# Unrolled attention steps, reordered, with value and output projections in three fp32r passes

**Profile.** One profiled execution on the slowest core, in us unless ns is written; L12 is line 12 of the kernel. 1 busy time (PEld: TensorE's weight loads), 2 busy tenths in 40 slices (PEclk: granted clock), 3 DMA queues, 4 the chain that ended last, 5 costly groups with the idle time before them and its releaser, 6 DMA issues.

```text
span 1100.4 us, 32519 instructions
## 1 busy us (share of the span) xinstructions
PE 970.2 (88%) x11444; PEld 883.9 (80%) x11445; DVE 643.7 (58%) x1949; ACT 590.7 (54%) x1564; POOL 360.5 (33%) x599
## 2 busy tenths in 40 slices
PE   5999999899898998999975599999999999999970
PEld 4788888788686877888763599999999999999960
DVE  2567667576565665776764354646464656465436
ACT  2555555455454554555642455656665656565634
POOL 0224444244344343444433123222322222322223
PEclk9999999899898998999985699999999999999985
DMA  6111331111111111110031225242524252522237
GB/s 227 31 36 40 115 102 49 40 45 59 31 59 41 50 41 50 41 50 31 26 106 32 57 48 131 42 124 38 136 41 117 50 134 38 134 39 40 48 38 305
DMA packets 55823, 78.70 MB, mean 72 GB/s; under 512 B 5616, under 2 KB 44784, under 8 KB 55472
## 3 DMA queue, kind: packets, MB, share of 16 engines
q1 hardware_dynamic: 39984, 57.45, 16.6%
q0 software_dynamic: 13536, 18.16, 9.8%
q10 hardware_dynamic: 2208, 1.73, 0.6%
HBM read 51.04 MB, written 28.66 MB: 72 GB/s over the span
## 4 chain that ended last, share of the span: by engine, by line
PE 76%; ACT 10%; issue 6%; DVE 4%; DMA 1%; ACTq 1%; POOL 1%; DVEq 0%; POOLq 0%; SPq 0%
PE bank L684 17%; PE bank L695 15%; PE bank L420 6%; PE bank L442 5%; PE bank L457 4%; PE bank L531 3%; PE bank L557 3%; PE bank L602 3%; PE bank L432 3%; PE bank L510 3%; PE bank L482 3%; ACT q_own L738 2%; PE bank L477 2%; ACT h_f L887 2%; ACT qkT L736 1%
## 5 line engine op out<-in xcount | busy, mean ns | idle before, releaser
L881 ACT ACTIVATE h_hi<-bank,bfc_s 128x256 fp32r<-128x256 f32 x288 | 140.0, 486 | 175.9 <-PE bank L684 175.8
L1282 POOL DMA_INDIRECT residual_sum<-y_w,meta_i x72 | 117.6, 1633 | 343.7 <-DVE y_w L1158 332.7
L1134 DVE TENSOR_TENSOR h_lo<-h_f,h_hi 128x256 fp32r<-128x256 f32 x288 | 122.7, 426 | 178.8 <-ACT h_f L887 176.6
L684 PE MATMUL bank<-xs_hi,w_hi 128*128 128x256 f32 x576 | 167.5, 291 | 16.0 <-DVE xs_lo L1116 8.9
L684 PE MATMUL bank<-xs_lo,w_hi 128*128 128x256 f32 x576 | 163.6, 284 | 0.0
L695 PE MATMUL bank<-w_hi,h_lo 128*128 128x256 f32 x576 | 162.6, 282 | 0.0
L695 PE MATMUL bank<-w_hi,h_hi 128*128 128x256 f32 x576 | 162.4, 282 | 0.0
L684 PE MATMUL bank<-xs_hi,w_lo 128*128 128x256 f32 x576 | 162.1, 281 | 0.0
L695 PE MATMUL bank<-w_lo,h_hi 128*128 128x256 f32 x576 | 161.1, 280 | 0.0
L887 ACT ACTIVATE h_f<-bank,bfc_s 128x256 f32<-128x256 f32 x288 | 139.9, 486 | 0.0
L684 PEld LDWEIGHTS bank<-xs_hi,w_hi 128*128 128x128 f32 x576 | 109.5, 190 | 19.1 <-issue 19.1
(11 more groups left out here) (163 smaller groups left out, 2017.5 us busy)
## 6 DMA issues: line engine op xcount, KB each, us to landing
rows<-sent_rows SPq DMA_DIRECT2D x37, 258.0 KB
xcT<-in_turned SPq DMA_DIRECT2D x32, 256.0 KB, 3.3
w_raw<-in_w_fc SPq DMA_DIRECT2D x8, 1024.0 KB, 6.6
w_raw<-in_w_proj SPq DMA_DIRECT2D x8, 1024.0 KB, 10.4
x_t<-in_x SPq DMA_DIRECT2D x32, 128.0 KB, 2.6
residual_sum<-x_row SPq DMA_DIRECT2D x32, 128.0 KB, 2.6
last_in<-residual_sum SPq DMA_DIRECT2D x8, 512.0 KB, 7.4
result<-last_out SPq DMA_DIRECT2D x8, 512.0 KB, 2.7
```

The costliest lines, as they stand in the source:

```text
L684: last = mm(ps_h[j % 4][:, 0:SLOT], w[:, at:at + P], v[:, k, :], start=(n == 0), stop=(n == 3 * NCH - 1))
L881: A(h_hi[j % 4][:, :], ps_h[j % 4][:, 0:SLOT], ACT.Gelu_apprx_tanh, bias=bias)
L1134: V.tensor_tensor(h_lo[j % 4][:, :], h_f[j % 2][:, :], h_hi[j % 4][:, :].bitcast(f32), ALU.subtract).then_inc(s["h_split"], 1)
L1282: G.indirect_dma_start(total, bass.IndirectOffsetOnAxis(meta_i[:, half:half + 1], 0), y_w[:, half, :], None, compute_op=ALU.add)\
```

**Old kernel.**

| | before |
|---|---|
| median of 3 runs | 1100.36 us (1100.25 to 1101.39) |
| profiled execution, its time / its span | 1102.18 us / 1100.4 us |
| TensorE (PE) busy, whole span | 970.2 us, 88% |
| VectorE (DVE) / ScalarE (ACT) / GpSimd (POOL) busy | 643.7 / 590.7 / 360.5 us |
| chain that ended last, by engine | PE 76%, ACT 10%, issue 6%, DVE 4% |
| PE busy, 300 to 500 us (attention) | 185.02 of 200 us, granted clock 0.97 |
| PE busy, 620 to 1070 us (experts) | 430.34 of 450 us, granted clock 0.99 |

**Reference program.**

```python
# retention: qkv = x @ W_qkv, 16 heads, decay mask, group norm   (value part: x @ W_qkv[:, 2C:])
# cross attention:
q = split(querys, Wq); k = split(keys, Wk); v = split(values, Wv)      # x @ W.T
weights = softmax(where(causal, q @ k.T * scale, -inf))
out = (weights @ v).reshape(B, T, D) @ Wo.T + bo
# mixture of experts: two of 8 experts by router, gelu between two projections
x = _layernorm(x + retention(x))
x = _layernorm(x + cross_attention(x, ctx, ctx))
x = _layernorm(x + experts(x))
```

**Patch.** The hardware loop is gone: all steps -1 to 35 are written out on every engine. On TensorE `att_values` moves ahead of `prep_qk`; on ScalarE `o_out` moves ahead of `qk_out` and `x2_again` to the end of the step. Both value projections and the output projection become three fp32r products (high by high, high by low, low by high). Their operands are split by new stages: `xc_high` (ScalarE, 128x512 copy per step), `xc_low` (VectorE, 128x512 subtraction), and `attT_low` (VectorE, 128x256 subtraction, placed between the second and the third `ret_decay`); `att_back_out` writes the high part. The weights are split once: `wv_hi`, `wv_lo` before the first step, `wo_hi` and `wo_lo` in the first two.

```diff
-        def steps(eng, step, between=None):
-
-            step(0, -1)
+        def steps(step, between=None):
+
+            step(-1)
             if between:
                 between()
-            for k in range(LEAD):
-                step(0, k)
-            with eng.Fori(LEAD // ROUND, B // ROUND - 1) as loop:
-                for k in range(ROUND):
-                    step(loop, k)
-            for k in range(B - ROUND, B + DRAIN):
-                step(0, k)
+            for k in range(B + DRAIN):
+                step(k)
...
             def prep_v(c):
                 pe.wait_ge(s["qk_out"], c.n + 1)
+                pe.wait_ge(s["xc_low"], c.n + 1)
                 if first(c, 1):
-                    pe.wait_ge(s["got_wv"], 32)
-                for i, w in enumerate((wvr_s, wva_s)):
+                    pe.wait_ge(s["wv_low"], 1)
+                for i in range(2):
                     for k in range(NCH):
-                        last = mm(ps_prep[:, i * C:(i + 1) * C], xcT[c.r][:, i, k, :], w[:, k, :],
-                                  start=(k == 0), stop=(k == NCH - 1))
+                        for n, (v, w) in enumerate(((xc_hi, wv_hi), (xc_hi, wv_lo), (xc_lo, wv_hi))):
+                            last = mm(ps_prep[:, i * C:(i + 1) * C], v[:, i, k, :], w[:, i, k, :],
+                                      start=(k == 0 and n == 0), stop=(k == NCH - 1 and n == 2))
                 last.then_inc(s["prep_v"], 1)
...
             def att_proj(c):
-                pe.wait_ge(s["att_back_out"], c.n + 1)
+                pe.wait_ge(s["attT_low"], c.n + 1)
+                if first(c, 1):
+                    pe.wait_ge(s["wo_low"], 1)
                 for k in range(NCH):
-                    last = mm(ps_f[:, 0:C], attT[:, k, :], wo_s[:, k, :], start=(k == 0), stop=(k == NCH - 1))
+                    for n, (v, w) in enumerate(((attT_hi, wo_hi), (attT_hi, wo_lo), (attT_lo, wo_hi))):
+                        last = mm(ps_f[:, 0:C], v[:, k, :], w[:, k, :], start=(k == 0 and n == 0),
+                                  stop=(k == NCH - 1 and n == 2))
                 last.then_inc(s["att_proj"], 1)
...
+                run(max_scores, At(k - 1))
+                run(att_values, At(k - 2))
+                run(prep_qk, At(k + 1))
+                run(logits, At(k - 3))
+                run(max_turn, At(k - 1))
+                run(o_turn, At(k - 2))
...
+            def xc_high(c):
+
+                act.wait_ge(s_turned[c.r], 16 * (c.g + 1))
+                if not first(c, 1):
+                    act.wait_ge(s["prep_v"], c.n)
+                A(xc_hi[:, :, :, :].rearrange("p a k t -> p (a k t)"),
+                  xcT[c.r][:, :, :, :].rearrange("p a k t -> p (a k t)"), ACT.Copy).then_inc(s["xc_high"], 1)
...
                 for r in range(2, NT):
-                    run(att_exp, At(loop, k - 2), r)
-                run(kx_out, At(loop, k + 1))
-                run(x2_T_out, At(loop, k - 3))
-                run(gap_exp, At(loop, k - 4))
-                run(qk_out, At(loop, k + 1))
-                run(x2_again, At(loop, k - 3))
-                run(o_out, At(loop, k - 2))
-                run(max_hi_out, At(loop, k - 1))
-                run(max_out, At(loop, k - 1))
-                if isinstance(loop, int) and k == 0:
+                    run(att_exp, At(k - 2), r)
+                run(xc_high, At(k + 1))
+                run(kx_out, At(k + 1))
+                run(x2_T_out, At(k - 3))
+                run(gap_exp, At(k - 4))
+                run(o_out, At(k - 2))
+                run(qk_out, At(k + 1))
+                run(max_hi_out, At(k - 1))
+                run(max_out, At(k - 1))
+                run(x2_again, At(k - 3))
+                if k == 0:
...
+            def xc_low(c):
+                flat = "p a k t -> p (a k t)"
+                dve.wait_ge(s["xc_high"], c.n + 1)
+                V.tensor_tensor(xc_lo[:, :, :, :].rearrange(flat), xcT[c.r][:, :, :, :].rearrange(flat),
+                                xc_hi[:, :, :, :].bitcast(f32).rearrange(flat), ALU.subtract).then_inc(s["xc_low"], 1)
+
+            def attT_low(c):
+                dve.wait_ge(s["att_back_out"], c.n + 1)
+                V.tensor_tensor(attT_lo[:, :, :].rearrange("p k t -> p (k t)"), ps_f[:, 0:C],
+                                attT_hi[:, :, :].bitcast(f32).rearrange("p k t -> p (k t)"), ALU.subtract)\
+                    .then_inc(s["attT_low"], 1)
+
...
+                for r in range(2):
+                    run(ret_decay, At(k), r)
+                run(attT_low, At(k - 3))
+                for r in range(2, NT):
+                    run(ret_decay, At(k), r)
+                run(ln2_stats, At(k - 3))
+                run(pick, At(k - 4))
+                run(ln2_norm, At(k - 3))
+                run(put, At(k - 4))
+                run(gn_moments, At(k))
+                run(gn_centre, At(k))
+                run(xc_low, At(k + 1))
+                run(ln1_stats, At(k))
```

More of the change, by code:

```diff
@@ L34, with __init__ @@
 class At:
[L37 to L41, removed]
+    def __init__(self, n):
+        self.n, self.r, self.g = n, n % ROUND, n // ROUND
     def exists(self):
-        return not self.fixed or 0 <= self.n < B
+        return 0 <= self.n < B
 class Chain:
@@ L121, in decoder_kernel @@
         wqk_s = ab("wqk_s", [P, NCH, 2 * C])
-        wvr_s = ab("wvr_s", [P, NCH, C])
-        wva_s = ab("wva_s", [P, NCH, C])
+        wv_s = ab("wv_s", [P, 2, NCH, C])
+        wv_hi = ab("wv_hi", [P, 2, NCH, C], f32r)
+        wv_lo = ab("wv_lo", [P, 2, NCH, C], f32r)
+        wo_hi = ab("wo_hi", [P, NCH, C], f32r)
+        wo_lo = ab("wo_lo", [P, NCH, C], f32r)
+        xc_hi = ab("xc_hi", [P, 2, NCH, T], f32r)
+        xc_lo = ab("xc_lo", [P, 2, NCH, T], f32r)
         wq_s = ab("wq_s", [P, NCH, C])
@@ L172, in decoder_kernel @@
         att_n = ab("att_n", [P, HPT, NT, HD])
-        attT = ab("attT", [P, NCH, T])
+        attT_hi = ab("attT_hi", [P, NCH, T], f32r)
+        attT_lo = ab("attT_lo", [P, NCH, T], f32r)
         l2st = ab("l2st", [P, 6])
@@ L226, in decoder_kernel @@
         ps_xs = bank[6]
-        names = """got_small got_wqk got_wk got_wv got_decay got_mix got_gn got_late consts_expert kvb_scaled bits_out zeroed cleared_first cleared
+        names = """got_small got_wqk got_wk got_wv got_decay got_mix got_gn got_late consts_expert kvb_scaled wv_high wv_low wo_high wo_low xc_high xc_low attT_low bits_out zeroed cleared_first cleared
             prep_qk qk_out prep_v v_out prep_kx kx_out
@@ L264, in first @@
         def first(c, k):
-            return c.fixed and c.n < k
+            return c.n < k
         def run(stage, c, *more):
@@ L323, in store_total @@
                     .then_inc(s_total[c.r], 16)
-            load(At(0, 0))
+            load(At(0))
             sp.dma_start(wqk_s[:, :, :], w_qkv[:, 0:2 * C].rearrange("(k p) n -> p k n", p=P))\
@@ L328, in _ @@
             sp.dma_start(decay[:, :, :], decay_c).then_inc(s["got_decay"], 16)
-            load(At(0, 1))
+            load(At(1))
             sp.dma_start(bits_f, bits_c).then_inc(s["got_mix"], 16)
             sp.dma_start(wo_s[:, :, :], wo_t.rearrange("(k p) n -> p k n", p=P)).then_inc(s["got_late"], 16)
-            load(At(0, 2))
+            load(At(2))
             def load_weights(e):
@@ L340, in load_weights, with step @@
                     .then_inc(s_wraw, 16)
-            def step(loop, k):
+            def step(k):
                 if k >= 0:
-                    run(load, At(loop, k + 3))
-                run(store_total, At(loop, k - 3))
-                if isinstance(loop, int) and k == LEAD - 1:
+                    run(load, At(k + 3))
+                run(store_total, At(k - 3))
+                if k == LEAD - 1:
                     sp.dma_start(bfc_s[:, :, :], b_fc).then_inc(s["consts_expert"], 16)
@@ L354, in step @@
                     load_weights(1)
-            steps(sp, step)
+            steps(step)
             sp.wait_ge(s["counts_ready"], 1)
@@ L554, in att_scores @@
                     for r in range(NT):
-                        if k == 0 and (not c.fixed or c.n + 2 < B):
+                        if k == 0 and (c.n + 2 < B):
                             pe.wait_ge(s["ret_decayed"], 4 * (c.n + 2) + r + 1)
@@ L571, in att_values @@
                 pe.wait_ge(s["att_exp"], 4 * (c.n + 1))
-                if not c.fixed or c.n + 2 < B:
+                if c.n + 2 < B:
                     pe.wait_ge(s["gn_moments"], c.n + 3)
@@ L621, in rank @@
                 pe.wait_ge(s["picked"], c.n + 1)
-                if not c.fixed or c.n + 1 < B:
+                if c.n + 1 < B:
                     pe.wait_ge(s["ln2_chain"], LN2 * (c.n + 1) + 1)
@@ L625, in rank, with step @@
                 mm(ps_f[:, E:2 * E], ones_b, hot_b[:, :], start=True, stop=True).then_inc(s["ranked"], 1)
[L627 to L646, removed]
+            def step(k):
+                run(ret_scores, At(k))
```

(82 more changed lines are left out.)

**Estimate beforehand.** TensorE was taken as the bound of the attention part, busy 93% from 300 to 500 us. Gains of 23 us (loop) and 30 us (steps) less 2 us (start) made 51 us, giving 1049 us, range 1031 to 1067.

**After the run.** The kernel now needs 2.4% less time.

The changed kernel takes 1074.7 us (median of 4 runs, 1072.45 to 1076.56) against 1100.34 us before; the ratio is 0.9764, with a 95% interval of 0.9743 to 0.9785. It is faster by 25.6 us, half of the 51 us that the prediction summed up, and 1074.7 lies outside its range of 1031 to 1067.

A forecast was written before the change was run, and what follows sets the result against it.

The forecast's parts named there:

- the sum of 51 us: Whole kernel: 23 us from the loop plus 30 us from 32 steps, less 2 us at the start.
- The term of the steps: All 32 steps: each 0.6 to 1.3 us shorter, about 0.95, after new copies and subtractions; 30 us in all.
- the subtraction that was to cost nothing: 128x512 subtraction on VectorE in each step: claimed to fall mostly into VectorE's wait for GpSimd.
- The loop, 23 us: Four back edges of the attention loop: written-out code removes 5.8 us at each, 23 us together.
- The passes, 0.64 us a step: Value and output products: 12 and 6 fp32r matmuls at 0.108 us each save 0.64 us a step.
- The order, at best 0.7 us: Between q and k projection and next scores: value products placed ahead save at best 0.7 us a step.
- The waits of 0.4 and 0.3 us that the prediction feared: Output projection held up 0.4 us behind two decay products; maxima's copy queued behind q and k copies, perhaps 0.3 us.
- The start, 2 us: Start of the kernel: splitting the weights costs 2 us.

**Why the prediction was wrong: the steps won 13 us and not 30, and the start and the end took 11 us back.**

**The main cause.** The gain is that of the written-out loop: the kernel before with only its loop written out has a ratio of 0.9769 to the kernel before, the whole change 0.9764. All else in the change adds up to about nothing (spans of 1076.7 and 1074.8 us): that it is faster, as predicted, rests on the loop alone. The new order wins 9.3 us in the 25 middle steps (413.6 to 404.3 us when it is added to the written-out loop), the fp32r passes win another 4.0 there (400.3). But outside of the middle what the passes need costs 13.5 us: 9.4 up to the fifth scores (69.7 to 79.1 us), 3.5 in the two steps that also split the first expert's weights, 0.6 in the rest. With the passes undone and the rest of the change kept, the kernel is faster than the changed one: 0.9688 (0.9660 to 0.9717) against 0.9764 (0.9743 to 0.9785).

**Where the sum of 51 us failed.** It added 23 us for the loop and 30 us for 32 steps that are each about 0.95 us shorter, and took off 2 us for the start. The loop brought 23.8. The term of the steps is the largest miss: 0.53 us in each of 25 steps, 13.2 us, since the passes won 0.46 us and the order 0.37, and the subtraction that was to cost nothing took 0.28 back. The start cost 7.2 us, and the end, which stood in no term, 4.1.

**The loop, 23 us: right.** The prediction read one step of 22.3 us at a loop turn against 16.5 and multiplied by four back edges. The loop written out alone took 23.7 us off the middle steps and left none longer than 16.6, so the long code showed no stall of its own on TensorE's chain. Before, TensorE stood idle in issue for 3.4 us on average at each back edge (13.6 us in four waits). Within each wait its granted clock fell to 0.5, that is 1.2 GHz instead of 2.4, and stayed there for 6.8 us, so the matmuls behind the wait took longer, in the step shown here 2.41 us for the scores (1.07 in a plain step) and 2.56 for the value products (1.73). The chain behind that wait:

```profile
280.17 2.41 PE bank L457 x16
...
283.63 2.56 PE bank L442 x8
```

The DMA records show a fetch at this place: the only packet that starts in the wait from 276.99 to 280.17 is one of 16 KB on the queue marked instruction, at 277.4, and the next of that queue follows at 280.6. Such a pair, 3.2 to 3.3 us apart, stands at each of the four back edges; in the written-out kernel no two of these packets are closer than 4.7 us. The Trainium skill, "Runtime: NRT & Kernel Launch", section "Instruction fetch mechanics", says that prefetch is sequential and that a taken branch to a page outside the window makes the engine wait for a fetch; the traces agree, with four waits of that kind in the middle steps of the looped kernel and none in those of the written-out one. The packet at 277.4 has landed after 1.0 us; what fills the rest of the 3.19 us no row shows.

**The passes, 0.64 us a step: too large, 0.46 in the chain.** The term that failed here is the price of an fp32r matmul. The prediction divided the expert matmuls' 17% share of the chain by all of their 1728 instructions and got 0.108 us. But the chain leaves out the stretches in which another engine ended last, so the share does not cover all 1728: 1482 of them stand in it. In the chain twelve value products take 1.42 us and six output products 0.71, 0.118 us each: 0.31 and 0.15 us below the fp32 ones.

**The order, at best 0.7 us: 0.37.** The prediction took what it could of the time between the end of the scores' copies (314.17) and the scores (315.85). In that time the chain ran over ScalarE's copy of the attention output (0.49 us) and the transposes that wait for it, and the new order did bring this copy forward. But the next thing in line was close behind: the row maxima on VectorE. With fp32 products and the new order the chain runs from the group mean over GpSimd's power (0.57 us), the first layer norm and the four reductions (2.40 us) to the transposes, and a step takes 16.17 us instead of 16.54.

**The subtraction that was to cost nothing: the step that failed in the middle of the kernel.** The prediction let the 128x512 subtraction of x fall into VectorE's wait for GpSimd, free of charge. It did fall into that wait, and it lengthened the wait. GpSimd's power, which VectorE waits for, took 0.56 us in every batch before; beside the subtraction its median is 0.986 us, as these lines of the kernel before and of the changed kernel show (minimum/median/maximum in ns):

```profile
L1214 POOL TENSOR_TENSOR grstd<-gvar,small x32: 548/560/567, 25.0 to 555.1; 128x1 f32<-128x1 f32 x32
```

```profile
L1254 POOL TENSOR_TENSOR grstd<-gvar,small x32: 549/986/1019, 31.9 to 529.8; 128x1 f32<-128x1 f32 x32
```

With the subtraction cut to one column the power is back at 0.562 us and the step falls from 16.00 to 15.72 us. With a VectorE operation of 0.48 us that reads an accumulator bank in its place, the power stays at 0.561 and the step at 15.72. So it is not VectorE's time that counts.

Two pairs in the kernel before show that it is where the operation reads, and neither its kind nor its size. GpSimd's addition `x_bo` takes 0.72 to 0.73 us in all 32 batches, though in 23 of them it starts beside a decay product, a VectorE operation of the same kind and size as the subtraction (128x512, 0.68 us) that reads one operand from a bank. And another power takes 0.55 us alone (3 batches), but 0.69 in the 28 batches in which it starts beside the first layer norm's addition, an operation of the same kind as the spare one but with both arrays in the state buffer:

```profile
310.66 0.49 DVE L954 SCALAR_TENSOR_TENSOR x_pre<-y_c,grstd,xb 128x256 f32<-128x256 f32 x1 [0.81 <-POOL grstd L1214]
310.86 0.69 POOL L1222 TENSOR_TENSOR x_row<-gap_s,small 128x1 f32<-128x1 f32 x1
```

This power ends 0.40 us after the operation beside it, the one beside the subtraction 0.41. The Trainium skill, "SBUF — State Buffer", section "Who interferes with whom", says that a VectorE instruction with two inputs in the state buffer contends with a GpSimd instruction that reads it, since its second input comes through the read interface that they share under an exclusive lock; one with at most one such input, outside the 2-port modes, does not. The trace agrees: the power that started at 313.58, during a subtraction from 313.46 to 314.15, ended at 314.56, while the one beside the operation that reads a bank was not held (0.56 us). So in a middle step the passes won 0.46 us in the products and lost 0.28 us in this place.

**The waits of 0.4 and 0.3 us that the prediction feared did not come in the middle steps.** The output projection follows the value products without a gap (306.39, after 304.97 + 1.42), and the copy of the maxima starts at 318.57, right behind the transpose that feeds it (318.20 + 0.33).

**The start, 2 us: 7.2.** The scores of the first batch came 4.4 us later and those of the fifth 7.2 us later. ScalarE works in order, and its first instruction now waited for the value weights to land (at 11.35 us) and split them, ahead of the copy that TensorE's first projections need. With the split behind that copy the first scores started at 15.6 us again, and the fifth at 71.2 instead of 79.1. Another part is the clock: from 46.76 to 50.17 it was granted at 0.5, right after TensorE had stood idle for 2.2 us, and three pieces of the chain (scores, transposes, value products) took 4.43 us there that take 2.95 with the later split, where it stayed at 1.00. The prediction put 2 us for the split and named nothing that waits behind it.

**The end: not in the sum.** In the steps that also split the first expert's weights, a step takes 18.2 and 19.8 us instead of 17.3. The chain of the changed kernel in the second of them:

```profile
499.80 0.82 DVE w_lo L1069 x2
...
501.01 1.28 DVE ret_p L935 x2
502.29 0.34 DVE attT_lo L962
...
502.68 0.98 PE bank L605 x6
503.66 1.15 PE bank L510 x8
504.80 2.02 PE bank L557 x16
506.82 0.43 PE bank L562 x16
507.25 0.49 PE bank L566 x4
```

The output projection waits for its low part, which stands on VectorE behind two pieces of the experts' split and two decay products. With fp32 products, which need no low part, these two steps took 34.4 us, as before (34.5). The second step holds a further loss: its granted clock was 0.5 from 504.14 to 507.56, and the last four pieces above take 4.09 us there, against 2.47 with the weights split later, where the clock was 1.00 and both steps took 18.2 us. So of the 3.4 us about 1.8 belong to the wait and 1.6 to the clock. That the place on VectorE costs the 1.8 us is read from the trace; no run moved it.

The sum as it came out: -23.8 for the back edges, -13.2 for 25 shorter steps, +7.2 up to the fifth scores, +3.4 in the two long steps and +0.7 after them, 25.7 with rounding.

**What to carry to other kernels.**

A gap in an engine's row is free only if what ends the gap does not slow down: before a VectorE operation is put into a wait for GpSimd, look at whether it has two operands in the state buffer, for with such an operation the wait itself grew here (from 0.56 to 0.99 us). A new stage costs what stands behind it in its engine's order, above all at the start and where two phases overlap; here that was 12.9 us with what the clock took, more than the 4.0 that the passes gained in the middle. The price of an instruction is read from a chain piece with its count (x12 in 1.42 us), not from a share of the whole chain.

**What the hardware showed that was not expected.**

Each back edge of the loop took about 5.9 us (23.8 in four), of which 3.4 were idle and the rest work at the lower granted clock. A GpSimd operation on 128x1 elements was held for 0.42 us by a VectorE subtraction beside it, but not by an operation of 0.48 us that read one operand from a bank. And the granted clock fell to 0.5 for 3.4 us in the second of the two long steps and not in the first, though TensorE had stood idle for 1.9 us before the output projection in both; what decides this no run here shows.
